# A graph network kernel with its set-up rearranged over two DMA queues and its sums zeroed in parts by two engines

## The diff under test

The first two loads of x stay on SyncE's queue; the other five are issued by ScalarE once the first has landed. The 16 loads of `fc_w1` and the first eight loads of edge scalars are issued by ScalarE in `prepare`, one a block, instead of by SyncE in `conv_edges`. The block words are read back after block 5, the segment and line stores go out one a block, and the index work on VectorE, TensorE and ScalarE is split or put behind other blocks. A table `idx8` that nothing reads is left out. The sums are no longer zeroed in one piece by VectorE at the start of `conv_edges`: GpSimd zeroes the first 21 blocks' sums in `prepare` as the residual rows there have been stored, and VectorE zeroes the other 28 in `conv_edges`, one after each of the first 28 pairs.

```diff
-        s.idx8 = sb("idx8", [P, GROUPS], I32)
...
         ("weights", "weights_zero", "hc_ok", "t_ok", "t_sb", "mm_ok", "mm_used", "y_ok"))
     stored = [s.sem("y_stored") for _ in range(2)]
-    res_stored, var_ok, sd_ok, stats_ok, nv, ds_ = (s.sem(n) for n in ("res_stored", "var_ok", "sd_ok", "stats_ok", "norm_step", "scale_step"))
...
-            def rows(n):
-                sp.dma_start(s.xr[:, 7 * n:7 * n + 7, :], a["x"][7 * n * P:7 * (n + 1) * P, :].rearrange("(k p) f -> p k f", p=P)).then_inc(x_ok[n], 16)
             for n in range(2):
-                rows(n)
+                sp.dma_start(rows_of(n), a["x"][7 * n * P:7 * (n + 1) * P, :].rearrange("(k p) f -> p k f", p=P)).then_inc(x_ok[n], 16)
...
-            for n in range(2, 7):
-                rows(n)
...
-                sp.dma_start(s.res_rows[k * P:(k + 1) * P, :], row_of(k)).then_inc(res_stored, 16)
+                sp.dma_start(s.res_rows[k * P:(k + 1) * P, :], row_of(k)).then_inc(res_stored[k // 7], 16)
...
+            def block_words():
                 sp.wait_ge(st_blk, 16)
                 sp.dma_start(s.blk[:, :], s.block_line.rearrange("n o -> o n")).then_inc(got_blk, 16)
...
+            def segment(n):
                 sp.wait_ge(seg_ok, 1)
-                for n in range(4):
-                    sp.dma_start(s.seg_rows[:, n * P:(n + 1) * P].rearrange("(c p) e -> p c e", p=P), seg[:, n, :, :]).then_inc(put, 16)
+                sp.dma_start(s.seg_rows[:, n * P:(n + 1) * P].rearrange("(c p) e -> p c e", p=P), seg[:, n, :, :]).then_inc(put, 16)
...
+            def line(n):
...
-                for n in range(6):
-                    sp.dma_start(by_kind[n], base6[0:SLOT_CHUNKS, n, :].rearrange("c (g s) -> c g s", s=SCORED)).then_inc(put, 16)
+                sp.dma_start(by_kind[n], base6[0:SLOT_CHUNKS, n, :].rearrange("c (g s) -> c g s", s=SCORED)).then_inc(put, 16)
...
-                for at, piece in ((0, blocks), (19, segments), (28, neighbours), (36, lines)):
+                for at, piece in ((0, blocks), (5, block_words), (25, segments), (31, neighbours)):
                     if k == at:
...
+                if 0 <= k - 26 < 4:
+                    segment(k - 26)
+                if 0 <= k - 40 < 6:
+                    line(k - 40)
+            for n in range(7):
+                sp.wait_ge(res_stored[n], 16 * 7)
+            sp.wait_ge(fc_in, 16 * GROUP)
+            sp.wait_ge(e8_in, 16 * 8)
...
+            for n in range(ZEROED // 7 * 2):
+                pool.wait_ge(res_stored[n], 16 * 7)
+                pool.memset(s.xr[:, 7 * n:7 * n + 7, :], 0.0).then_inc(zeroed, 1)
...
@@ -431,10 +432,6 @@
                 v.tensor_scalar(t_slot, tf, float(ROWS - 1), None, ALU.min).then_inc(slot_idx, 1)
                 v.tensor_copy(bi, bf).then_inc(blk_ok, 1)
                 step(v.tensor_scalar(negb, bf, -float(P), None, ALU.mult))
-                blocks_of(GROUPS, jg, bg)
-                step(v.tensor_tensor(tg, jg, bg, ALU.subtract))
-                step(v.tensor_scalar(tg, tg, 2.0, p8odd, ALU.mult, ALU.add))
-                v.tensor_scalar(s.idx8[:, :], tg, 8.0, p_and7, ALU.mult, ALU.add)
...
                 step(v.tensor_copy(srcf.rearrange("p (c e) -> p c e", e=P), sd[:, :, 0:P]))
                 for c in range(SLOT_CHUNKS):
                     v.tensor_scalar(dstf[:, c * P:(c + 1) * P], sd[:, c, P:2 * P], negb[:, c:c + 1], None, ALU.add).then_inc(tr, 1)
+
...
-                for at, piece in ((9, lambda: deviations(1, FIRST, BLOCKS)), (16, segments), (26, ends), (34, lines), (40, ended)):
+                for at, piece in ((9, lambda: deviations(1, FIRST, BLOCKS)), (16, segments), (19, masks), (29, ends), (37, lines), (42, ended)):
                     if k == at:
                         piece()
...
+            def slots(c):
+                if c == 0:
+                    pe.wait_ge(tr, SLOT_CHUNKS)
...
+            def first_marks():
...
-                for at, piece in ((20, slots), (37, neighbours), (43, ended)):
+                if 0 <= k - 17 < SLOT_CHUNKS:
+                    slots(k - 17)
+                for at, piece in ((26, first_marks), (40, neighbours), (45, ended)):
                     if k == at:
                         piece()
 
...
                 act.wait_ge(var_ok, n + 1)
                 nc.scalar.activation(s.nmr[:, lo:hi], s.rstd[:, lo:hi], ACT.Sqrt).then_inc(sd_ok, 1)
 
...
+            def slots(c):
+                act.wait_ge(pe_tr, c + 1)
+                nc.scalar.activation(s.src_x[:, c * P:(c + 1) * P], s.ps[:, 6 + c % 2, 0:P], ACT.Copy)
+                nc.scalar.activation(s.dst_x[:, c * P:(c + 1) * P], s.ps[:, 6 + c % 2, P:2 * P], ACT.Copy)
+                nc.scalar.activation(s.edge_x[:, :, c * P:(c + 1) * P],
+                                     s.ps[:, 4 + c % 2, :].rearrange("p (q e) -> p q e", e=P), ACT.Copy).then_inc(ev, 1)
+
+            def edge_weight(n):
+                w8 = s.w8[:, :].rearrange("p (q m) -> p q m", q=8)
+                if n == 0:
+                    act.wait_ge(fc_zero, 1)
+                act.dma_start(w8[8 * n:8 * n + 8, n // 2, n % 2 * 64:n % 2 * 64 + 64], a["fc_w1"]).then_inc(fc_in, 16)
+
+            def edge_scalars(pair):
+                if pair == 0:
+                    act.wait_ge(got_blk, 16)
+                block = act.value_load(s.blk[0:1, 2 * pair:2 * pair + 1], min_val=0, max_val=pair)
+                act.dma_start(first_e8(s)[pair * 16:pair * 16 + 16, :], a["ea8_rows"][bass.ds((pair - block) * 16, 16), :]).then_inc(e8_in, 16)
+
+            act.wait_ge(x_ok[0], 16)
+            for n in range(2, 7):
+                act.dma_start(rows_of(n), a["x"][7 * n * P:7 * (n + 1) * P, :].rearrange("(k p) f -> p k f", p=P)).then_inc(x_ok[n], 16)
             deviation(0, 0, FIRST)
             for k in range(BLOCKS):
                 if k == FIRST - 3:
@@ -615,8 +633,12 @@
                 if k >= 2:
                     act.wait_ge(t_ok, k - 1)
                 normed(nc, s, hc[:, k % 2, :], k, True).then_inc(hc_ok, 1)
-                if k == 22:
-                    slots()
+                if 0 <= k - 19 < SLOT_CHUNKS:
+                    slots(k - 19)
+                if 0 <= k - 27 < GROUP:
+                    edge_weight(k - 27)
+                if 0 <= k - 36 < 8:
+                    edge_scalars(k - 36)
             act.wait_ge(last_t, 1)
             for n in range(2):
                 nc.scalar.activation(s.last_x[:, n * 512:(n + 1) * 512], s.ps[:, 6 + n, :], ACT.Copy)
...
+ZEROED = 21
...
+def first_e8(s):
+
+    return s.z[:, BLOCKS * 512:BLOCKS * 512 + P]
...
-            sp.wait_ge(wz, 2)
-            for n in range(GROUP):
-                sp.dma_start(w8[8 * n:8 * n + 8, n // 2, n % 2 * 64:n % 2 * 64 + 64], a["fc_w1"]).then_inc(wt, 16)
+            sp.wait_ge(wz, 1)
             for h in range(2):
                 sp.dma_start(w2[h * 64:(h + 1) * 64, h * FEAT:(h + 1) * FEAT], a["fc_w2"]).then_inc(wt, 16)
-            for pair in range(PAIRED):
+            for pair in range(8, PAIRED):
 
                 g, u = pair // 8, pair // 8 % 2
                 block = sp.value_load(s.blk[0:1, 2 * pair:2 * pair + 1], min_val=max(0, pair - PAIRS + 1), max_val=min(pair, BLOCKS - 1))
                 if pair % 8 == 0 and g >= 2:
...
-            pe.wait_ge(wt, 16 * (GROUP + 2))
...
-                if q == 0:
-                    pe.wait_ge(got8[u], (g // 2 + 1) * 128)
+                if q == 0 and g:
+                    pe.wait_ge(got8[u], (g + 1) // 2 * 128)
...
+            pe.wait_ge(wt, 16 * 2)
...
-            v.memset(s.w8[:, :], 0.0).then_inc(wz, 1)
             v.memset(w2, 0.0).then_inc(wz, 1)
-            v.memset(s.z[:, 0:BLOCKS * 512], 0.0).then_inc(zero_ok, 1)
-            dve.wait_ge(zero_ok, 1)
...
+            def zero(block):
+                v.memset(s.z[:, block * 512:(block + 1) * 512], 0.0).then_inc(zero_ok, 1)
...
+                if ZEROED <= pair < BLOCKS:
+                    dve.wait_ge(zero_ok, pair - ZEROED + 1)
...
+                if ZEROED + pair < BLOCKS:
+                    zero(ZEROED + pair)
```

More of the change, by code:

```diff
@@ L245, in prepare @@
     stored = [s.sem("y_stored") for _ in range(2)]
-    res_stored, var_ok, sd_ok, stats_ok, nv, ds_ = (s.sem(n) for n in ("res_stored", "var_ok", "sd_ok", "stats_ok", "norm_step", "scale_step"))
+    res_stored = [s.sem("res_stored") for _ in range(7)]
+    fc_zero, fc_in, e8_in, zeroed = (s.sem(n) for n in ("fc_zero", "fc_in", "e8_in", "zeroed"))
+    var_ok, sd_ok, stats_ok, nv, ds_ = (s.sem(n) for n in ("var_ok", "sd_ok", "stats_ok", "norm_step", "scale_step"))
     x_ok = [s.sem("x_ok") for _ in range(7)]
@@ L277, in prepare @@
     fwd, bwd, npre, npost = (seg[:, n, :, :] for n in range(4))
-    cmp = seg_flat[:, 0:GROUPS * 48]
+    cmp = seg_flat[:, 0:SLOT_CHUNKS * 48]
     m = [0]
@@ L284, in small @@
         return v if dt is F32 else v.bitcast(dt)
-    io_f, io_p, j_i, jg_i = small(P, I32), small(1, I32), small(SLOT_CHUNKS, I32), small(GROUPS, I32)
```

(40 more changed lines are left out.)

## What the kernel has to compute

```python
h = jnp.maximum(_layernorm(x, axis=-1), 0.0)
s0 = x0 @ sc_w0 * a * inv_mul
y0 = x0 @ lin1_w0 * a * inv_mul
...
h = jax.nn.silu(edge_scalars @ fc_w1 * (1.0 / math.sqrt(NES))) * SILU_NORM
w = h @ fc_w2 * (1.0 / math.sqrt(FCN))
...
xg0 = y0[edge_src]
...
mids = jnp.concatenate([mid0, mid1, mid2.reshape(-1, 3 * MUL), mid3.reshape(-1, 3 * MUL)], axis=1)
agg = jax.ops.segment_sum(mids, edge_dst, num_segments=n)
```

## Baseline

| quantity | value |
|---|---|
| time, median of 3 runs | 4796.29 us (4795.19 to 4797.39) |
| time of the profiled execution | 4815.22 us |
| its span in the trace | 4813.4 us |
| granted TensorE clock, mean | 0.798 of full speed |
| busy: PE, DVE, ACT, POOL | 3113.4, 3030.3, 2537.1, 2820.6 us |
| last store of `prepare` issued | 160.93 us |
| first instruction of `conv_edges` | 166.94 us |
| first message computed in `conv_edges` (DVE L873) | 195.84 us |

### One profiled run, no edit

The page is one execution under the profiler, slowest core; times in us unless marked ns, Lnnn a source line. Parts: engine busy times, 40 slices in busy tenths (PEclk is TensorE's granted clock), DMA queues, the critical chain, the costliest instruction groups (busy, mean ns, idle before and its releaser), DMA issues. The chain is left out here.

```text
span 4813.4 us, 56729 instructions
## 1 busy us (share of the span) xinstructions
PE 3113.4 (65%) x11125; PEld 1890.6 (39%) x11125; DVE 3030.3 (63%) x8020; ACT 2537.1 (53%) x7729; POOL 2820.6 (59%) x2967
## 2 busy tenths in 40 slices
PE   4699999999999883455555555555355555555551
PEld 3344444444444472333333333343233433334341
DVE  7788888888888753455554555557355554555557
ACT  3588888888888642333333333334233333333347
POOL 2366666666666405666666666638666666666652
PEclk8899999999999996777777667777667677776776
DMA  5332323223333244444444444425444444444435
GB/s 161 98 86 85 88 85 87 85 85 87 89 87 87 71 130 138 111 121 123 129 118 128 116 128 128 118 73 154 117 114 128 129 117 129 116 128 125 121 108 162
DMA packets 274567, 540.54 MB, mean 112 GB/s; under 512 B 73156, under 2 KB 161983, under 8 KB 274240
## 3 DMA queue, kind: packets, MB, share of 16 engines
q0 software_dynamic: 134912, 376.36, 28.7%
q1 hardware_dynamic: 132308, 154.29, 10.2%
q10 hardware_dynamic: 7020, 6.40, 0.4%
HBM read 495.47 MB, written 41.31 MB: 112 GB/s over the span
## 5 line engine op out<-in xcount | busy, mean ns | idle before, releaser
L1247 POOL DMA_INDIRECT arena<-h_rows,idx x1856 | 1773.8, 956 | 1108.8 <-issue 507.7
L1382 PE MATMUL ps<-arena,z 128*128 128x264 f32 x3712 | 1357.2, 520 | 316.9 <-DVE arena L1494 188.8
L769 POOL DMA_INDIRECT arena<-y_rows,idx x928 | 910.2, 981 | 692.0 <-ACT arena L800 292.9
L1306 ACT ACTIVATE z<-z 128x256 f32<-128x256 f32 x928 | 378.5, 408 | 1419.3 <-PE ps L1382 692.0
L1502 DVE TENSOR_TENSOR z<-ps,z 128x264 f32 x928 | 396.8, 428 | 1156.4 <-remote 648.7
L1382 PEld LDWEIGHTS ps<-arena,z 128*128 128x128 f32 x3712 | 883.5, 257 | 543.2 <-DVE arena L1494 228.0
L798 ACT ACTIVATE arena<-arena 128x128 f32<-128x128 f32 x2784 | 914.9, 399 | 189.2 <-DVE arena L885 168.1
L840 PE MATMUL ps<-arena 128*128 128x512 f32 x1856 | 905.0, 611 | 39.6 <-DVE z L893 31.4
L1298 ACT ACTIVATE z<-iota,dst_x 128x128 f32<-128x128 f32 x1856 | 642.5, 393 | 26.3
L1494 DVE TENSOR_TENSOR arena<-arena,ps 128x520 f32<-128x520 f32 x928 | 631.2, 685 | 0.0
L840 PEld LDWEIGHTS ps<-arena 128*128 128x128 f32 x1856 | 345.9, 194 | 529.0 <-issue 526.9
(11 more groups left out here) (231 smaller groups left out, 3052.1 us busy)
## 6 DMA issues: line engine op xcount, KB each, us to landing
z<-lo_rows SPq DMA_DIRECT2D x116, 512.0 KB
arena<-h_rows,idx POOLq DMA_INDIRECT x1856
arena<-y_rows,idx POOLq DMA_INDIRECT x928
z<-seg_rows SPq DMA_DIRECT2D x232, 64.0 KB
h_rows<-arena SPq DMA_DIRECT2D x98, 132.0 KB, 1.8
arena<-h_rows SPq DMA_DIRECT2D x98, 132.0 KB, 2.9
arena<-res_rows SPq DMA_DIRECT2D x98, 128.0 KB, 2.8
z<-in_ea_rows SPq DMA_DIRECT2D x464, 8.0 KB
```

Of the source, the lines that this page charges most:

```text
L769: pool.indirect_dma_start(out=ring[:, r, :], out_offset=None, in_=s.y_rows, in_offset=bass.IndirectOffsetOnAxis(ap=rows_of[:, u, n:n + 1], ...
L1247: pool.indirect_dma_start(out=ring[:, u * SCORED + n, :], out_offset=None, in_=h_rows, in_offset=bass.IndirectOffsetOnAxis(ap=s.idx[:, u, ...
L1306: nc.scalar.activation(sel[:, q % SELS, :, :].rearrange("p k n -> p (k n)"), away[:, q % 2, :, :].rearrange("p k n -> p (k n)"), ACT.Relu, ...
L1382: last = t.matmul(ps[:, bank[q % 4], 0:ROW], sel[:, q % SELS, k, :], ring[:, u * SCORED + 2 * q + k, :], start=(k == 0), stop=(k == 1))
```

## On the chip

About level: a run takes 0.42% less time than it did.

The changed kernel takes 4781.92 us in the median of 22 runs (4752.43 to 4792.58), against 4796.41 us for the kernel before in 22 runs made beside them (4764.43 to 4824.94). The ratio is 0.9958 with a 95% interval of 0.9942 to 0.9973, so the gain is 13 to 28 us. The medians differ by 14.5 us, the ratio stands for 20 us.

A forecast was written before the change was run, and what follows sets the result against it. Where the change acts, waits rather than one engine were taken to bound the kernel. Edge convolution 13 us (18 less 5) and set-up 7 us (6 + 7 - 6) made 20 us: 4796 - 20 = 4776 us, range 4757 to 4793.

The forecast's parts named there:

- Earlier scaling: Start of the edge convolution: with weights and scalars loaded and 21 blocks zeroed beforehand, ScalarE begins scaling 18 us earlier.
- VectorE's other memsets: Edge convolution: zeroing the other 28 blocks costs VectorE 12 us, partly falling into gaps; 5 us charged as loss.
- The unused table: Set-up: leaving out its 3.06 us compare and a reduction takes about 6 us off VectorE's path ahead of the statistics.
- Half of the two waits: Set-up: of VectorE's waits of 7.11 and 7.71 us, 15 us together, half comes back, 7 us.
- ScalarE's loads in the set-up: Set-up: ScalarE issuing eight scalar loads (9 us) and 16 weight loads (perhaps 3 us), half hidden, loses 6 us.
- The forecast's way to a slower kernel: ScalarE's 12 us of issuing fully exposed, VectorE's 12 us of zeroing on the path: about 4799 us; slower, chance 0.06.
- the set-up's 7 us: Set-up stage: net gain of 7 us, from 6 for the table plus 7 for the waits less 6 for ScalarE's loads.

## Review

### Why the change brought 14 to 20 us, and where the prediction was right and wrong

The forecast was 4776 us, 20 us less than before, with a range of 4757 to 4793. The kernel takes 4781.92 us, 14.5 us less by the medians and 20 us less by the ratio to the kernel before (0.9958, interval 0.9942 to 0.9973). The total fell into the range and its sign was right; several of its terms were not.

**The main cause.** Two stretches ahead of the steady work became shorter. The set-up stage ends 7.1 us earlier, and the edge convolution has its 33rd add 9.8 us sooner after its own start (134.7 us for 144.5 us), 16.9 us together. The second gain is that of a join. The first pairs need VectorE, free of its 20.96 us memset, and edge weights and scalars that have landed; before, the two ran side by side. With the whole memset put back alone the 33rd add came at 143.7 us, with the loads put back alone at 143.6 us, with both put back at 145.3 us. One part without the other thus brings 1.6 or 1.7 of the 10.6 us. At the first add it is 1.4 or 2.1 of 6.3 us. The picture is less sharp at the 28th add, where the loads alone bring 5.4 and the zeroing in parts alone 1.7 of 10.6 us; that too is less than the whole. Each of these figures is from one trace.

In times, putting back the zeroing moved the ratio from 0.9958 to 0.9990 (0.9979 to 1.0002), which is just clear of the changed kernel's interval. Putting back the loads moved it to 0.9976 and both to 0.9977, with intervals that overlap it. The set-up alone is thus worth 0.23% (interval 0.01 to 0.44%), 11 us. The new edge part on the old set-up had its 33rd add at 135.8 us, but a time ratio of 1.0004 (0.9986 to 1.0021), so its gain is shown in the stage and not in the whole time.

The traces show where the gain arises, and not that it lasts. The changed kernel's lead of 16.9 us at the 33rd add was 8.1 us at the 100th, and at the 463rd of the 464 adds it was 8.1 us behind, with the same code and at a mean granted clock of 0.97 against 0.98. The new start of the stage need not bring that: with the same start and the table computed again, the stretch from the 33rd to the 100th add took 210.6 us, against 221.2 us in the changed kernel and 212.4 us before. That a gain is left at the end rests on the repeated runs.

**Earlier scaling, forecast at 18 us: the event was right, what hung on it was not.** ScalarE's first scaling moved from 22.6 us into the stage to 4.0 us, 18.6 us sooner. The step that failed is the one that took this for the gain of the stage. Only the first eight pairs' scalars were moved; those of pairs 8 to 15 are needed by the third octet (four pairs that TensorE computes at once), which it takes in its order before the weights of pair 3. TensorE waited 14.93 us for them, until 25 us into the stage, and the first add came 4.9 us sooner, not 13 or 18. With these eight loads moved into the set-up as well, the wait went and the 33rd add came another 5.4 us sooner, while the time ratio stayed at 0.9957. A load that bound nothing behind a 21 us memset became the next wait as soon as the memset was gone; the loop order showed it beforehand.

**VectorE's other memsets, charged at 5 us: too much.** With the 28 memsets of about 0.48 us VectorE was 94.58% busy from 195 to 295 us, against 81.18% from 200 to 300 us before. Yet the 28 pairs from the first add took 88.5 us after the change, 88.9 us with all else as changed and one whole memset ahead of them, and 91.0 us before. They fell into gaps.

**The unused table, credited with 6 us: some 3 us.** The statistics did start 6.7 us sooner. But VectorE then waited in blocks 1 and 2, counted from 0, with the transfers of x under way (4.54 us at 31.75 and 4.51 us at 42.28), and block 4 was scaled only 2.8 us sooner. With the table computed again block 4 came 3.3 us later and the set-up ended 2.7 us later. That x was issued by two engines did not end these waits: with the table computed, block 4 was scaled at 51.07 us with two issuers and at 50.98 us in the old set-up with one. The DMA engines' busy share in the first 40 us was 0.90 and 0.72 by stretches of 20 us before, and 0.88 and 0.75 after. The Trainium skill, "DMA: Bandwidth & Descriptors", section "Issuing engines are not separate DMA queues", says that transfers of all issuing engines run on the same 16 DMA engines and that a second issuer saves only the time of issuing. These traces are in line with it.

**Half of the two waits, 7 us: some 4 to 5 us, and from other places.** The forecast wanted half of a 7.11 us wait ahead of block 1 and of a 7.71 us wait around block 21. The first gave nothing: with the table computed again and the new order kept, block 4 was scaled at 51.07 us, against 50.49 us before. The second, where the slot transposes had held TensorE and ScalarE, went, and from block 20 to 21 the lead of the changed kernel grew from 3.4 to 10.9 us. But it shrank to 4.3 us by block 34, where the slot copies, the segment stores and more now go between blocks, so some 1.5 us more is left than the 2.8 us of block 4. Another 3.6 us came at block 39, which no term had: before, VectorE waited 3.52 us there behind the six line stores in SyncE's queue, and these now go out one a block. The lead was 8.1 us at the last block, 7.1 us at the start of the next stage.

**ScalarE's loads in the set-up, charged at 6 us: nothing.** With them taken out the set-up ended at 161.2 us, and with GpSimd's memsets taken out too at 158.78 us; with both in it ended at 159.8 us. Added to the old set-up, both left its end at 166.74 us against 166.94 us. In most blocks where ScalarE issued edge scalars (118 to 139 us) it still waited 0.9 to 2.1 us for TensorE, so it was not the limit there. The forecast's way to a slower kernel rested on this cost and on the memsets', and neither was there.

So the set-up's 7 us was right by luck: 6 + 7 - 6 us were forecast, and some 3 us for the table, 4 to 5 us for the reordering and nothing for ScalarE's loads were found. The edge stage gave 9.8 us at the 33rd add where 13 us were forecast.

**What stays open.** In the changed kernel's trace SyncE's small instructions, with a median of 29 ns, take up to 0.71 us each between about 164 and 180 us, so that its eight loads need 21 us where 1.14 us apiece was read before. VectorE, ScalarE and GpSimd pause in the same stretch. Every trace has such a stretch, but not at the same place. It begins 4 to 13 us after the stage's start in the five kernels with the first loads moved out. Before the change it begins at 197 us and with the loads put back at 189 us, once SyncE has issued the first 16 loads of scalars. So in the traces it eats part of what the moved loads give. No run isolates this, nor shows whether the unprofiled runs have it; if they don't, TensorE's wait is shorter in them, which would fit the unchanged time of the kernel that had the second eight loads moved as well.

### What to carry to other kernels

When two preparations run side by side at the start of a stage, move both or neither, and look one group further: the first load not moved becomes the next wait. Issues and small memsets placed where an engine waits about 1 us a step cost nothing that could be seen here, while work taken off ahead of a stretch that waits for transfers gave back less than half of its length. A gain of 10 us in a kernel whose runs differ by up to 60 us is found by milestones in the stages, read at more than one point, and only repeated runs show whether it lasts to the end.

### What the runs showed of the hardware

- Reading one block word into a register took SyncE 0.27 us in the median. The Trainium skill, "Runtime: NRT & Kernel Launch", section "Instruction fetch mechanics", gives about 200 ns per register for register loads, which it describes as loads from HBM. The word here lies in SBUF, and the trace lies somewhat above the page's figure.
- GpSimd's memset of 128x1792 took 1.59 us, 0.89 ns a column, where VectorE's whole memset took 20.96 us for 25088 columns, 0.84 ns a column. The six memsets in the set-up did not delay it.
- The same code of the edge stage took 651 us at a mean granted clock of 0.99 and 674 us at 0.96 for 208 pairs, in different runs. This is larger than either gain of the change.
